# A deformable convolution: half of the width per step, three placing jobs with the convolution between them, 18 by 64 placing tiles

**Profile.** One profiled execution on the slowest core, in us unless ns is written; L12 is line 12 of the kernel. 1 busy time (PEld: TensorE's weight loads), 2 busy tenths in 40 slices (PEclk: granted clock), 3 DMA queues, 4 the chain that ended last, 5 costly groups with the idle time before them and its releaser, 6 DMA issues.

```text
span 1504.2 us, 75053 instructions
## 1 busy us (share of the span) xinstructions
PE 1269.3 (84%) x31956; PEld 879.0 (58%) x31957; DVE 852.9 (57%) x1276; ACT 599.4 (40%) x845; POOL 681.5 (45%) x510
## 2 busy tenths in 40 slices
PE   0799999903998699878999999999999999999922
PEld 0355455501333233347888888888888888888811
DVE  4566755466666244345556565656656566666552
ACT  1000000032111112035676666667676667665402
POOL 3455454303664385704636455554646455553000
PEclk9999999956999799979999999999999999999965
DMA  9910000055555622876777777877787777866100
GB/s 254 344 51 0 0 0 0 0 181 192 155 159 163 241 55 55 262 134 140 153 164 168 160 176 151 177 154 172 156 165 169 161 177 151 181 148 146 50 13 7
DMA packets 253114, 202.68 MB, mean 135 GB/s; under 512 B 185425, under 2 KB 219435, under 8 KB 252831
## 3 DMA queue, kind: packets, MB, share of 16 engines
q1 hardware_dynamic: 251886, 187.26, 52.8%
q10 hardware_dynamic: 528, 13.70, 2.2%
q0 software_dynamic: 672, 1.42, 0.3%
HBM read 102.82 MB, written 99.52 MB: 135 GB/s over the span
## 4 chain that ended last, share of the span: by engine, by line
PE 78%; DMA 6%; DVE 5%; issue 4%; SPq 2%; ACT 2%; POOL 2%; ACTq 1%; DVEq 0%; POOLq 0%
PE ps L1293 31%; PE ps L1344 17%; PE ps L1332 15%; PE ps L1354 9%; PE ps L1318 5%; DMA early<-in_x 2%; DMA l_scratch<-mixing 1%; DMA images<-in_x 1%; DMA g_scratch<-images 1%; DVE images L1144 1%; POOL images L717 1%; ACT reached L814 1%; SPq L430 1%; DVE images L1077 1%; PE ps L1436 1%
## 5 line engine op out<-in xcount | busy, mean ns | idle before, releaser
L1293 PE MATMUL ps<-mixing,kernels 128*128 128x448 f32 (+1 forms) x1344 | 516.9, 548 | 116.9 <-POOL mixing L676 114.8
L1293 PEld LDWEIGHTS ps<-mixing,kernels 128*128 128x128 f32 (+1 forms) x1344 | 226.4, 169 | 406.1 <-issue 277.7
L676 POOL TENSOR_TENSOR mixing<-images 128x560 f32 (+1 forms) x224 | 274.5, 1257 | 304.0 <-PE ps L1293 130.4
L1344 PE MATMUL ps<-images,early 32*32 32x108 f32 x18560 | 266.5, 264 | 38.4 <-DVE images L1144 20.4
L717 POOL TENSOR_TENSOR images<-reached 72x1080 f32<-72x1080 f32 x116 | 286.4, 2489 | 17.7 <-DMA w_scratch<-images 10.6
L1344 PEld LDWEIGHTS ps<-images,early 32*32 32x32 f32 x18560 | 233.1, 103 | 78.4 <-issue 69.1
L699 POOL COPY windows<-strips 128x640 f32<-128x640 f32 x116 | 81.8, 737 | 382.0 <-PE ps L1318 362.6
L1332 PE MATMUL ps<-images,place_sb 36*128 36x180 f32 x2832 | 235.5, 319 | 1.8 <-DVE images L1144 1.5
L1139 DVE COPY images<-ps 128x648 f32<-128x648 f32 x174 | 157.9, 908 | 136.7 <-PE ps L1344 131.8
L1332 PEld LDWEIGHTS ps<-images,place_sb 36*128 36x128 f32 x2832 | 219.0, 188 | 12.3 <-issue 12.3
L778 ACT ACTIVATE early<-ps,chan 128x448 f32<-128x448 f32 (+1 forms) x56 | 35.4, 632 | 470.8 <-PE ps L1293 455.9
(11 more groups left out here) (99 smaller groups left out, 504.2 us busy)
## 6 DMA issues: line engine op xcount, KB each, us to landing
w_scratch<-images SPq DMA_DIRECT2D x232, 151.9 KB
images<-w_scratch SPq DMA_DIRECT2D x232, 151.9 KB
strips<-g_scratch SPq DMA_DIRECT2D x29, 583.0 KB, 5.0
kernels<-x_scratch SPq DMA_DIRECT2D x116, 116.0 KB, 2.6
x_scratch<-images SPq DMA_DIRECT2D x28, 464.0 KB, 2.7
images<-in_x SPq DMA_DIRECT2D x8, 1568.0 KB, 15.7
early<-in_x SPq DMA_DIRECT2D x28, 448.0 KB, 3.8
out<-mixing SPq DMA_DIRECT2D x112, 112.0 KB
```

The costliest lines, as they stand in the source:

```text
L676: nc.gpsimd.tensor_tensor(mixed[:, a, i, :].rearrange("p (r x) -> p r x", r=LINES), lines(images, g, n, one), lines(images, g, n, other), ...
L1293: mm = pe.matmul(conv_ps[a][0:m, i, :], kernel, mixed[:, a, i, ky * W // 2:ky * W // 2 + HALFC], start=(ky == 0), stop=(ky == 2))
L1344: mm = pe.matmul(dst, turned[q, w, c], hats[q, at:at + SLOTS], start=True, stop=True)
```

**Starting point.**

| | before |
|---|---|
| time, median of 3 runs | 1491.81 us (1491.38 to 1493.54) |
| the profiled execution's own time, its span | 1506.18 us, 1504.2 us |
| TensorE busy in the span | 1269.3 us (84%) |
| VectorE, ScalarE, GpSimd busy | 852.9, 599.4, 681.5 us |
| mean granted clock of TensorE | 0.942 |
| copy of the rows above for the next unit (L1156), 128x2160, 29 times | 1408 ns each |
| bytes moved by DMA | 202.68 MB, mean 135 GB/s |

**Task.**

```python
def reference(x, ...):                      # x: [8, 32, 112, 112], f32
    x = x + conv_block(_gn(x))              # 3x3 conv, 1x1 conv, batch norm, leaky relu, clip
    x = x + deform_block(_gn(x))            # _gn: 32 groups of one channel each
    return x

def deform_block(x, w_off, b_off, w, b):    # kernel 3, stride 1, pad 1
    offset = conv2d(x, w_off, b_off)        # [8, 18, 112, 112]: (dy, dx) of each of 9 taps
    for k in range(9):                      # each tap of each pixel is sampled at its own place
        py = base_y + k // 3 + offset[:, 2 * k]
        px = base_x + k % 3 + offset[:, 2 * k + 1]
        samples.append(bilinear_sample(x, py, px))   # zero outside the image
    return einsum('kbhwc,ock->bohw', samples, w) + b
```

**Patch.** A step covers one half of the width with its own samples, and is convolved by itself: 56 columns of the width, 4 rows, in tiles of 64 by 64 (a pair of images by a pair of quads). The convolution is split by its three rows of taps, one part after each of three placing jobs. A placing job fills banks 0 to 3 and covers both rows of the tiles; its matmuls are of 18 partitions by 64 columns, two quads each, on four row groups and two column groups. All rows of a step lie in one tile and are waited for at once. The two sample rows above a step are kept aside (`keep`) and brought back (`carry`) per half. The rows of offsets come in another order, in four transfers; `reached` gets a second buffer, and ScalarE's six smaller activations for it run between its copies of the placed weights. x1 and the output are moved as pairs of images.

```diff
@@ -59,18 +59,21 @@
 NW = 10
 HALVES = -(-(W + LY) // (LX * NW))
 PART = NW * LX
-LAT = HALVES * PART
+HALF_W = W // HALVES
+LAT = (HALVES - 1) * HALF_W + PART
+BOTH = HALVES * PART
 NR = GROUP_ROWS // LY
 QUADS = 4
+NPAIR = QUADS // 2
 RU = QUADS * LY
 DU = -(-G * NR // QUADS)
 SLOTS = TAPS * LY * LX
-LINE = (RU + LY) * LAT
+LINE = (RU + LY) * PART
 BATCHES = ((0, 3), (3, 4), (7, 3))
 NS = len(BATCHES)
 RUN = 4 * LX
 NP = LX // 2
-JOBS = LY * NP
+JOBS = NP
 IP = IB // 2
 BESIDE = LAT - LX + WX - PITCH
 STRIP = (RU + NJ - 1) * PITCH + BESIDE
...
@@ -122,9 +126,9 @@
 
 def window_rows(strip, quad, half):
 
-    first = strip[:, quad * LY * PITCH + half * PART:]
+    first = strip[:, quad * LY * PITCH + half * HALF_W:]
     return bass.AP(tensor=first.tensor, offset=first.offset,
-                   ap=[first.ap[0], [LY * PITCH, 2], [LX, NW], [PITCH, WY], [1, WX]])
+                   ap=[first.ap[0], [NPAIR * LY * PITCH, 2], [LX, NW], [PITCH, WY], [1, WX]])
 
 
 def some(view, start, *dims):
...
+        place_sb = sb("place_sb", [P, LX, 2 * Q])
         inside_sb = sb("inside_sb", [UP, BS, BS])
...
@@ -202,8 +206,9 @@
             return flat.rearrange(f"p ({' '.join(names)}) -> p {' '.join(names)}", **dict(zip(names, shape)))
 
         hats = instead(P, IB * NW * SLOTS)
-        rows = instead(P, LY, 2, TAPS * PART)
-        weight = instead(OBACK, IB, NJ, NJ, LAT)
+        rows = instead(P, 2, NPAIR, TAPS * PART)
+        weight = instead(OBACK, IB, NJ, NJ, BOTH)
+        above = instead(P, HALVES, TAPS, LY * PART)
         taken[0] = LEN
         sampled = instead(P, TAPS * LINE)
...
+        reaches = [mixing[0:OBACK, 0:NJ * 2 * IB * BOTH].rearrange("p (j a n) -> p j a n", j=NJ, a=2), reached[:]]
...
@@ -365,26 +373,21 @@
             for unit in range(last - (last - first) % 2, last):
                 body(unit, unit % 2)
 
-        def samples_of(half, i, bank):
+        def samples_of(i, bank):
 
             first, n = BATCHES[i]
             n *= LX
             src = sets[i % 2][:, bank:bank + 2, 0:TAPS * LY * RUN].rearrange(
                 "p k (t s x) -> p k t s x", t=TAPS, s=LY)[:, :, :, :, 0:n]
-            dst = some(sampled, (1 + bank) * LY * LAT + half * PART + first * LX,
-                       (LY * LAT, 2), (LINE, TAPS), (LAT, LY), (1, n))
+            dst = some(sampled, (1 + bank // 2) * LY * PART + first * LX,
+                       (NPAIR * LY * PART, 2), (LINE, TAPS), (PART, LY), (1, n))
             return src, dst
 
-        def job_bank(j, e):
-
-            return (2 * j + e) % 8
-
         def hats_of(j, e):
 
-            ly, pair = divmod(j, NP)
             n = 2 * NW * TAPS
-            src = ps[:, job_bank(j, e), 0:2 * n].rearrange("p (n s) -> p n s", s=2)
-            return src, some(hats, e * n * LY * LX + ly * LX + 2 * pair, (LY * LX, n), (1, 2))
+            src = ps[:, LY * e:LY * (e + 1), 0:2 * n].rearrange("p l (n s) -> p l n s", s=2)
+            return src, some(hats, e * n * LY * LX + 2 * j, (LX, LY), (LY * LX, n), (1, 2))
 
         def general(eng, body):
 
...
@@ -493,8 +496,13 @@
                 sp.dma_start(strips[:, a, :], src).then_inc(strip_landed[a], 16)
 
             def load_offsets(unit, a):
-                src = l_dram[0:1, bass.ds(unit * RU * OROW, RU * OROW)].rearrange("o (p n) -> (o p) n", n=OBLK)
-                sp.dma_start(o_back[:, a, 0:OBLK], src).then_inc(offsets_in[a], 16)
+                src = l_dram[0:1, bass.ds(unit * RU * OROW, RU * OROW)]
+                for q in range(2):
+                    for ly in range(LY):
+                        own, first = (q * LY + ly) * NPAIR * TAPS, (q * NPAIR * LY + ly) * TAPS
+                        sp.dma_start(o_back[own:own + NPAIR * TAPS, a, 0:OBLK], bass.AP(
+                            tensor=src.tensor, offset=src.offset + first * OBLK,
+                            ap=[[LY * OROW, NPAIR], [OBLK, TAPS], [1, OBLK]])).then_inc(offsets_in[a], 16)
 
             def store_weights(unit, images_of):
                 own = w_dram[bass.ds(unit * HALVES, HALVES), :, :, :]
@@ -506,13 +514,15 @@
                                      weight[:, b, :, :, h * PART:(h + 1) * PART].rearrange(
                                          "p y x n -> p (y x) n")).then_inc(weight_stored[b], 16)
 
-            by_line = w_dram.rearrange("t b j (q l n) -> t b (j q) l n", q=QUADS, l=LY)
-
-            def load_rows(t, ly):
+            by_line = w_dram.rearrange("t b j (q l n) -> t b (j q) l n", q=2, l=LY)
+
+            def load_rows(t):
                 for e in range(2):
-                    sp.dma_start(rows[e * 2 * C:e * 2 * C + JJ * QUADS, ly, :, :],
-                                 by_line[bass.ds(t, 1), 2 * e:2 * e + 2, :, ly, :].rearrange(
-                                     "o b m n -> (o m) b n")).then_inc(rows_landed[ly], 16)
+                    for ly in range(LY):
+                        first = (e * LY + ly) * C
+                        sp.dma_start(rows[first:first + JJ * 2, :, :, :].rearrange("p b q n -> p b (q n)"),
+                                     by_line[bass.ds(t, 1), 2 * e:2 * e + 2, :, ly, :].rearrange(
+                                         "o b m n -> (o m) b n")).then_inc(rows_landed, 16)
 
             def weights_stored(unit):
                 for stored in weight_stored:
@@ -520,35 +530,35 @@
                     sp.sem_inc(waits_over, 1)
 
             def next_rows(t):
-                for ly in range(LY):
-                    sp.wait_ge(place_done, JOBS * t + NP * (ly + 1))
-                    sp.sem_inc(waits_over, 1)
-                    load_rows(t + 1, ly)
+                sp.wait_ge(place_done, JOBS * (t + 1))
+                sp.sem_inc(waits_over, 1)
+                load_rows(t + 1)
 
             def load_x1(unit, a):
-                for j in range(QUADS):
-                    sp.dma_start(x1_back[j * C:(j + 1) * C, a, :].rearrange("p (b n) -> p b n", b=IB),
-                                 x1_images[:, :, bass.ds((unit * RU + j * LY) * PITCH, LY * PITCH)]).then_inc(
+                for h in range(2):
+                    sp.dma_start(x1_back[h * 2 * C:(h + 1) * 2 * C, a, :].rearrange("p (q n) -> p q n", q=IP),
+                                 x1_pairs[:, :, bass.ds((unit * RU + h * HALF) * PITCH, HALF * PITCH)]).then_inc(
                                      x1_landed[a], 16)
 
             def store_out(unit, a, g=None):
 
-                for j in range(QUADS):
-                    pair = unit * QUADS + j - 1
-                    src = out_sb[j * C:(j + 1) * C, a, :].rearrange("p (b n) -> p b n", b=IB)
+                for h in range(2):
+                    pair = unit * QUADS + 2 * h - 1
+                    src = out_sb[h * 2 * C:(h + 1) * 2 * C, a, :].rearrange("p (q n) -> p q n", q=IP)
                     if g is not None:
-                        own = g
-                    elif 0 <= pair < G * NR and pair % NR < NR - 1:
-                        own = pair // NR
+                        own, skip, n = g, 0, 2
                     else:
-                        sp.sem_inc(out_stored[a], 16)
-                        continue
-                    dst = out_images[:, own * IB:(own + 1) * IB, bass.ds((pair - own * NR) * LY * W, LY * W)]
-                    sp.dma_start(dst, src).then_inc(out_stored[a], 16)
+                        good = [p for p in (pair, pair + 1) if 0 <= p < G * NR and p % NR < NR - 1]
+                        if not good:
+                            sp.sem_inc(out_stored[a], 16)
+                            continue
+                        own, skip, n = good[0] // NR, good[0] - pair, len(good)
+                    dst = out_pairs[:, own * IP:(own + 1) * IP, bass.ds((pair + skip - own * NR) * LY * W, n * LY * W)]
+                    sp.dma_start(dst, src[:, :, skip * LY * W:(skip + n) * LY * W]).then_inc(out_stored[a], 16)
 
             def serve(unit, a, more, g=None):
                 if not isinstance(unit, int) or unit > 0:
-                    sp.wait_ge(summed, unit + 1)
+                    sp.wait_ge(summed, HALVES * unit + 1)
                     sp.sem_inc(waits_over, 1)
                     store_out(unit - 1, 1 - a, g)
...
                         pool.wait_ge(weight_stored[b], 16 * HALVES * unit)
                     pool.sem_inc(waits_over, 1)
                     nc.gpsimd.tensor_tensor(
-                        weight[:, b, :, :, :], some(flat, (IB + b) * LAT, (0, NJ), (step, NJ), (1, LAT)),
-                        some(flat, b * LAT, (step, NJ), (0, NJ), (1, LAT)), ALU.mult).then_inc(weight_ready, 1)
+                        weight[:, b, :, :, :], some(flat, (IB + b) * BOTH, (0, NJ), (step, NJ), (1, BOTH)),
+                        some(flat, b * BOTH, (step, NJ), (0, NJ), (1, BOTH)), ALU.mult).then_inc(weight_ready, 1)
 
             pool.wait_ge(g1_stored[0], 16)
             for n in range(NCH):
                 mix_lines(1, G - 1, n, n % 2, n == NCH - 1)
                 if n == 1:
-                    complement(0)
```

(243 more changed lines are left out.)

38 lines of the change are left out of this document (21 added, 17 removed).

**Outcome.** The edit cost 19.0% of the run time.

The kernel after takes 1775.62 us (1771.96 to 1777.51) against 1491.6 us before in the same comparison: a ratio of 1.190 (1.188 to 1.193), slower by 284 us, where 1447 us was forecast. Ratios are of fast executions alone; only the two kernels with a second row buffer, further down, had slow ones too.

A forecast was written before the change was run, and what follows sets the result against it. TensorE was taken to bound the last stage; placing -3.1, convolution +1.9 and waits -0.4 gave -1.6 us a unit, -46 us in 29 units, with 1 or 2 us lost at the start: 1447 us, range 1408 to 1488.

The forecast's parts named there:

- the sum: Per unit of the last stage: placing -3.1, convolution +1.9, waits -0.4, together -1.6 us, or -46 us in 29 units.
- The strongest way to slower: Rows fetched between a step's last placing job and the next's first, plus ScalarE's longer chain: 2 us a step, 1520 us; slower 0.12.
- The clock: TensorE's clock in the last stage, 650 to 1430 us, was read as 0.99.
- Placing: Last stage: 96 records on eight disjoint tiles take 2.3 us a step, which saves 3.1 us a unit.
- Convolution: Last stage: 72 records a step on four tiles take 3.6 us a step, 7.2 a unit, 1.9 us more.
- Waits on the copying engines: TensorE's waits on ScalarE's and VectorE's copies: 0.65 us a step, 1.3 a unit, 0.4 less than before.

**Why the prediction was wrong.**

**Main cause.** The change was forecast to save 45 us (1491.8 to 1447) and cost 284, because its loads come too late: they are narrow, and the rows that placing needs stand behind them. A unit's offsets come in four transfers with an outer dimension of two, and were in flight two at a time for 168 us; the rows of weights come in transfers of 18 rows, up to nine packets at a time, in place of 36 rows and twelve. TensorE waited 191.3 us for the rows, where it waited for none before. With the offsets in one transfer the kernel took 1616.0 us, 160 less; with rows of 36 as well 1542.7, with 44.0 us of that wait left; and with the rows issued ahead of output, strip and offsets as well 1476.7, and the wait on the rows was 1.6 us. Each cost grows with the others: the same offset transfers cost 44 us in the kernel before (1542.8 us, with 26.1 us of wait), 127 with the rows issued first, and 160 in the change.

**The step that failed: the loads have no term in the sum.** The sum is made of placing, convolution and the waits on the copying engines; how the offsets and the rows are loaded was put at nothing, without a reason. The bytes are indeed about the same (201.73 against 202.68 MB), but the time in which they land is not: the wait on the rows alone is 6.6 us a unit (191.3 in 29 units), where the whole forecast was a gain of 1.6. The only thing said of DMA was that it is 0.73 busy, and that is a mean over sixteen engines; it says nothing of a transfer that two of them carry alone. In the change the share fell to 0.54, while two engines held everything up.

**"The strongest way to slower" had the right place and the wrong size.** It named the fetch of the rows between two steps, in some 7 us, and allowed 2 us a step for it and for ScalarE's longer chain, 1520 us, at a chance of 0.12. (Two us in each of 58 steps are 116, which gives 1563 on top of 1447; 1520 comes out about right only if the 2 us take in the 0.65 that the sum has already.) Against the sum the change lost 329 us, 5.7 a step. The window was right: 7.5 us lie between the end of the last placing job and the end of the next step's turning (1017.7 to 1025.2). But SyncE, busy with four issues of offsets, asked for the rows only at 1020.5, when 4.7 us of it were left. Before, the rows of such a step were asked for 1.6 us before placing ended (923.0), and landed at 926.5, ahead of the end of turning at 929.1:

```profile
921.41 2.64 SPq L513 DMA_DIRECT2D images<-w_scratch  x4
```

What stands ahead of the rows was mis-sized too: output, x1, strip and offsets (2 x 224 + 2 x 232 + 581 + 4 x 65 KB, 1.75 MB) are issued in the 8 us just before (in the 5 us before, with the offsets in one transfer). The rows landed 12 us after they were asked for in the change and 10 us with the offsets in one transfer. In the last units, in which no offsets are loaded any more, the waits on rows were 0.8 us at most. ScalarE was not the wait: it ended 6.8 us of TensorE's idle time in the last stage, the rows 191.3.

**The clock was taken as given.** It was read as 0.99 and left so. After the 7.8 us in which TensorE stood still, the granted clock was 0.50 for the next 12 us, so a placing job took 1.51 us instead of 0.87, and the three placing jobs with their convolutions 11.7 us (1033.0 to 1044.7) instead of about 6.9 (1016.1 to 1023.0, at full clock). The wait thus costs about 8 us directly and 5 more through the clock, and there are 24 such waits: some 300 us in all, which is what lies between the change and the kernel with offsets in one transfer, rows of 36 and rows issued first (1775.6 and 1476.7 us). In that kernel the clock is 1.00 again.

**Placing: about right.** 2.3 us a step were forecast; in the kernel of 1476.7 us, at full clock, the chain shows three jobs of 0.80 us, 2.4. The small tiles do run side by side, since 32 records of 180 columns take 0.80 us, 25 ns each, where they took 81 on two large tiles. Eight at once were estimated at 20 ns and a bound by weights at 26; the 25 fit the second, though no run shows that weights are what binds.

**Convolution: direction right, size off.** 3.6 us a step were forecast, against 2.7 (half of 5.36) before. The chain of the same kernel shows 1.30 and 1.35 for two of the three parts, about 4.0 a step. That is 0.4 us a step, some 20 us in 58 steps, that the sum missed.

**Waits on the copying engines: the size about right, the wrong engine.** 0.65 us a step were forecast, mainly from ScalarE's 1.9 us a job. In the kernel of 1476.7 us TensorE stands idle for 41.3 us ahead of sampling and 3.8 ahead of placing, 0.78 us a step. But most of it is VectorE's, 33.6 us ahead of sampling against 20.4 before: it brings the rows above back (1.28 us for 1080 elements, where half of the 1.41 us for 2160 was assumed) only once two parts of the convolution are done, and then still has to copy the last job's 720 elements (0.91 us).

**What TensorE's part of the change is worth** is seen only in that kernel: 1476.7 against 1496.5 us, 1.4% faster (0.986, 0.985 to 0.988), 20 us where the sum had 46. The longer convolution is the larger part of the difference. The figure shows what the work on TensorE costs once the rows are there in time; it is no kernel to use, as its offsets and weights lie on other partitions than their readers expect. With every value in its place the best that was measured is the change with the rows issued first, 1637.1 us, still 9.4% slower than before.

**Not settled.** Whether fetching the rows a step earlier would have been enough by itself. The two runs with a second row buffer also doubled TensorE's loop body and took 1955 and 1972 us, most likely for that reason. The kernel before was not run with its rows issued first; as its placing waited 1.8 us in all, little can be expected of it. And no kernel was built that has wide transfers and every value in its place.

**What to carry to other kernels.**

When a change re-orders a transfer, look at the outermost dimension of both its sides before the bytes: an outer dimension of two had the offsets' packets in flight two at a time, 18 rows nine and 36 rows twelve. A mean DMA share well under one is no room for such a transfer, and whatever is needed first has to be issued ahead of bulk traffic that can wait: here the order of SyncE's issues alone was worth 139 us. The clock that followed a wait made TensorE pay for it again: here a wait of 8 us cost some 5 us more.

**What the runs showed of the hardware.**

- A transfer's engines follow its outer dimension, and two transfers that share engines queue on them: packets of the rows were in flight nine at a time (18 rows) or twelve (36 rows), of the offsets two at a time. In the change the rows fell to two in flight for 91 us: in one fetch 32 of their 144 packets, the share of two engines out of nine, started only when the offsets' last packets were done (1027.4). The Trainium skill, page "DMA: Bandwidth & Descriptors", section "Why a DMA increments its semaphore by 16 and not by 1", says that a transfer issued by SyncE takes the lowest-numbered engines of the sixteen. By that rule all narrow transfers meet on the same engines; the rows' fall to two in flight agrees, though no trace here names the engines.
- Issuing itself can be held up while earlier transfers are under way: an issue of a weight store took 0.81 us in the median and 5.96 at most in the kernel after, and 0.35 and 1.71 before.
- A loop body of two steps on TensorE made it load 4.78 MB of instructions (292 packets) where one step a body loads 0.13 MB (8 packets), and it stood idle for 320 us ahead of sampling with nothing else to wait for. The kernel took 339 us more than with the same transfers and one step a body (1955 against 1616 us). It also asks for its rows earlier, but on them TensorE didn't wait.
- Tiles of 18 rows by 64 columns on four row groups and two column groups overlap as well as was hoped: 25 ns a record of 180 columns.
